# TensorE's order within an attention tile: the value product before the next position tables

### Which function is being tuned?

```python
scores  = einsum('bhqd,bhkd->bhqk', Q, K) * scale
c2p = take_along_axis(einsum('bhqd,shd->bhqs', Q, pos_key) * scale, rel_pos)
p2c = swapaxes(take_along_axis(einsum('bhkd,shd->bhks', K, pos_query) * scale, p2c_pos))
probs = softmax(scores + c2p + p2c)
ctx   = einsum('bhqk,bhkd->bhqd', probs, V)
```

### What does the change do?

In each step of the main loop the call that makes half a table moves from before the value product to behind it. Nothing else changes: no instruction is added or removed, and the other engines' lists are the same.

```diff
                     score(it, t)
                     turn(it, tr)
-                    if half is not None:
-                        generate(it * HPT + g, g, half)
                     n, kb = k // TT, k % TT
                     if kb == 0:
                         pe.wait_ge(copied, at(it * TILES + k + TT))
...
                                      probsT[n % 2][:, kb, :], start=kb == 0, stop=kb == TT - 1)\
                         .then_inc(summed, 1)
+                    if half is not None:
+                        generate(it * HPT + g, g, half)
```

### What does the profiler show before the change?

The page is one execution under the profiler, slowest core; times in us unless marked ns, Lnnn a source line. Parts: engine busy times, 40 slices in busy tenths (PEclk is TensorE's granted clock), DMA queues, the critical chain, the costliest instruction groups (busy, mean ns, idle before and its releaser), DMA issues. The chain is left out here.

```text
span 6581.2 us, 108583 instructions
## 1 busy us (share of the span) xinstructions
PE 5999.4 (91%) x31326; PEld 4233.5 (64%) x31326; DVE 3380.5 (51%) x6637; ACT 2617.2 (40%) x4210; POOL 1655.6 (25%) x1436
## 2 busy tenths in 40 slices
PE   5446999999999999999999966799999999999999
PEld 3343555555555555555555555688888888888888
DVE  3333555555555555555555557555555555555555
ACT  1112444444444444444444411244444444444444
POOL 0002222222222222222222212222222222222222
PEclk7777999999999999999999967799999999999999
DMA  4556777777777777777777743333333333333333
GB/s 112 170 173 213 243 240 242 239 240 239 239 240 239 240 241 238 239 238 239 239 239 241 240 139 113 130 106 120 108 122 106 122 122 106 122 106 120 108 117 112
DMA packets 787841, 1185.51 MB, mean 180 GB/s; under 512 B 46352, under 2 KB 629297, under 8 KB 787692
## 3 DMA queue, kind: packets, MB, share of 16 engines
q1 hardware_dynamic: 513084, 912.41, 44.5%
q10 hardware_dynamic: 274736, 272.86, 12.5%
HBM read 808.88 MB, written 376.25 MB: 180 GB/s over the span
## 5 line engine op out<-in xcount | busy, mean ns | idle before, releaser
L720 ACT ACTIVATE at_probs<-at_scores,at_negmax 128x512 f32<-128x512 f32 x1030 | 743.5, 722 | 1757.0 <-DVE at_negmax L783 1754.9
L783 DVE CUSTOM_DVE_ANT_0 at_scores<-at_bS,at_CS 128x512 f32<-128x512 f32 x1030 | 708.6, 688 | 1297.8 <-PE at_bS L839 1284.4
L875 PE MATMUL at_bX<-at_probsT,at_val 128*32 128x512 f32 (+1 forms) x2048 | 1062.1, 600 | 58.7 <-ACT at_probsT L728 55.0
L839 PE MATMUL at_bS<-at_ident,at_PS 128*128 128x128 f32 x6692 | 1022.1, 291 | 0.0
L839 PEld LDWEIGHTS at_bS<-at_ident,at_PS 128*128 128x128 f32 x6692 | 825.7, 191 | 251.3 <-issue 251.3
L1338 POOL TENSOR_TENSOR ex_wlo<-ex_raw,ex_whi 128x768 fp32r<-128x768 f32 x266 | 492.6, 1853 | 1676.7 <-ACT ex_whi L1365 1676.7
L1381 ACT ACTIVATE ex_hidhi<-ex_hid 128x512 fp32r<-128x512 f32 x528 | 334.0, 633 | 1080.6 <-DVE ex_hid L1402 1060.4
L1396 DVE SCALAR_TENSOR_TENSOR ex_gated<-ex_pu,ex_raw,ex_silu 128x512 f32<-128x512 f32 x528 | 396.6, 751 | 702.8 <-ACT ex_silu L1377 491.9
L834 PEld LDWEIGHTS at_bS<-at_st 64*128 64x128 f32 x1030 | 188.5, 183 | 872.0 <-issue 638.0
L685 POOL TENSOR_TENSOR at_CS<-at_CS,at_tri_val 128x384 f32<-128x384 f32 x259 | 258.5, 998 | 1847.4 <-DMA at_CS<-scrC 1847.3
L1442 PE MATMUL ex_po<-ex_whi,ex_hidhi 128*128 128x256 f32 x2112 | 607.6, 288 | 17.7 <-DVE ex_hidlo L1405 16.4
(11 more groups left out here) (169 smaller groups left out, 8954.5 us busy)
## 6 DMA issues: line engine op xcount, KB each, us to landing
at_CS<-scrC SPq DMA_DIRECT2D x259, 768.0 KB, 4.5
at_PS<-scrP SPq DMA_DIRECT2D x259, 768.0 KB, 6.6
ex_share<-wT SPq DMA_DIRECT2D x267, 512.0 KB, 4.2
scrC<-at_genC ACTq DMA_DIRECT2D x260, 512.0 KB, 3.0
scrP<-at_genP ACTq DMA_DIRECT2D x260, 512.0 KB, 4.1
ex_raw<-in_wexp SPq DMA_DIRECT2D x267, 385.0 KB, 3.1
at_st<-stack SPq DMA_DIRECT2D x260, 192.0 KB, 5.3
at_tab<-tabs SPq DMA_DIRECT2D x260, 128.0 KB, 6.2
```

Of the source, the lines that this page charges most:

```text
L720: nc.scalar.activation(probs[t % 2][:, :], scores[t % 2][:, :], ACT.Exp, bias=negmax[:, qb:qb + 1], scale=-1.0).then_inc(exped, 1)
L783: nc.vector.tensor_tensor_reduce(out=scores[t % 2][:, :], in0=b_S[t % 2][:, :], in1=CS[n % HPT][:, col(qb, 0):col(qb, T)], scale=-SCALE, s ...
L839: mm = nc.tensor.matmul(b_S[t % 2][:, kb * P:(kb + 1) * P], PS[n % HPT][:, c:c + P], ident[:, :], start=False, stop=True, skip_group_check ...
L875: nc.tensor.matmul(b_X[n // 2][r:r + rows, :], val[n // 2][:, kb, DKS * (n % 2):DKS * (n % 2) + rows], probsT[n % 2][:, kb, :], start=kb = ...
```

### What were the times without the change?

| what | value |
|---|---|
| time, median of 3 runs | 6593.64 us (6589.91 to 6604.42) |
| span of the profiled execution | 6581.2 us |
| TensorE matmuls, whole span | 5999.4 us, 91% |
| VectorE, whole span | 3380.5 us, 51% |
| ScalarE, whole span | 2617.2 us, 40% |
| exponentials between 1300 and 3700 us | 762, which is 190.5 heads, 12.60 us each |
| fills (L771) in that stretch | 143.1 + 132.9 + 119.5 + 90.2 us over some 191 heads |

### What happened to the run time?

Run time stayed within half a per cent, up by 0.42%.

The kernel with the change takes 6625.48 us (median of 5 runs, 6610.36 to 6634.49) against 6593.64 us before: the ratio is 1.0042, 95% interval 1.0028 to 1.0056. It is slower, by 28 us as the ratio has it (the two medians lie 32 us apart), and not by the 151 us that were forecast. The profiled execution took 6623.7 us.

The account below looks back on a forecast made before the run. TensorE is busiest, but a chain through ScalarE's copy and VectorE's fill keeps pace; 0.72 us later, less a little from the fill, leaves 0.6 us times 256 heads, 154 us, giving 6745 us, range 6680 to 6805.

Parts of the forecast that it names:

- nothing to spare: Attention, TensorE meeting the probability copy: the product starts 0.20 us after its weight load could have; 40.4 us lost over 191 heads.
- the first half of the tables has room: Attention's first-half position tables: putting the 1.04 us value product ahead of them was claimed to fit, unlike the second half.
- A consumer elsewhere starts 0.29 us after a product's end.: ScalarE's second-half table copy: starts 0.29 us after its product, near 10.79, so copy and fill come 0.72 us later.
- the last table product would end 0.97 us later: Second-half tables on TensorE: about 0.97 us of value product ahead moves the last product's end from 9.53 to 10.50.
- strongest way to not slower: Chain: fill at its shortest saves 0.44 us, semaphore under 0.29 us, time stays 6594 us; within 0.2% given 0.05.
- The change removes no work.: TensorE's list: the value product, 1.04 us, only moves ahead of the tables in two of four tiles.
- The part taken back by the fill: VectorE's fill, 2.54 us average, 2.1 shortest: longer heads move GpSimd's addition out, so 0.6 us is kept of some 0.7.

### Why the prediction had the direction right and the size wrong

The main cause, with its number: the change lengthened the chain from the tables to the next head's first value product, and TensorE's wait there grew from 0.23 to 0.69 us a head; but the same change made TensorE's own list 0.36 us a head shorter, so that only 0.10 us a head, about 26 us in 256 heads, was left of it. The forecast had 0.60 us a head. Of the 0.50 us that it was too high, 0.28 come from a copy that starts sooner after its product than was assumed, and 0.19 from the shorter list, which it had at nothing.

**Which chain.** The prediction held that the second half of the tables, ScalarE's copy of it, VectorE's fill (it writes the constant regions of the tables), the bias, an exponential and the copy of the transposed probabilities lead to the value product that opens the next head, and that this chain had nothing to spare. That was right. Moving the second half alone cost 0.97%, and delaying only ScalarE's copy, with TensorE's order as it was, cost 1.10%. With the fill put behind the next bias, out of the chain, the wait went altogether: 12.34 us a head in the old order and no idle time on TensorE. From the fill's end to the opening product it is 2.02 us before and 1.99 after on average, so there was 0.03 us of room. That the first half of the tables has room was right too: moved alone, it made the kernel 0.48% faster.

**"A consumer elsewhere starts 0.29 us after a product's end."** This step failed. That the last table product would end 0.97 us later was right (1.27 us after the transposes' start before, 2.24 after). But the 0.29 us was read from VectorE's bias, and ScalarE's copy of the second half starts 0.04 us after its product's end, on average over 165 heads. So the copy came not 0.72 us but 0.44 us later after the transposes (1.84 us before, 2.27 after, on average). The kernel before has no row for this time, because there the copy always stood behind an exponential, 0.57 us after its product on average. The prediction named a cost under 0.29 us only as its strongest way to not slower, and kept 0.29 in the sum.

**"The change removes no work."** This step failed as well. No instruction goes, but the weights' shape changes once less in each step with tables. Before, the tables (64 rows by 128 columns) stood between transposes (128x128) and the value product (128x32 or 128x17), and the scores (64x128) followed the value product. After, tables and scores stand side by side. Each change of shape costs TensorE 0.15 to 0.19 us on average, measured with TensorE alone; in the kernel the step went from 2.59 to 2.40 us on average. The Trainium skill states such a rule in "TensorEngine Tiling (Array Packing)", Key Properties: changing the tiling mode, not just the tile, drains TensorE. With the weights' shape taken for the mode, the runs agree: a change of shape cost 0.15 to 0.19 us, and going from one half of the rows to the other in one shape cost nothing (0.12 us for a pair). Two steps of each head gain, and the lists of the kernels show it: 12.37 us before, 12.19 or 12.21 with one half moved, 12.01 with both.

**Where the gain lies.** The first half's gain lies inside the chain, between one opening value product and the tables that lead to the next, so it shortens the head. From the opening value product to the transposes of the second-half step TensorE took 5.52 us before and 5.33 after, 0.19 less, and moving the first half alone made the kernel 0.48% faster. The second half's gain comes behind those tables and only turns into wait while the chain sets the pace.

**The part taken back by the fill.** The prediction gave 0.12 us to a fill that collides less with GpSimd. From the start of its first instruction to the end of its last a fill took 2.32 us before and 2.18 after, 0.14 less: about right in size. The 2.54 us that the prediction gives as its mean is the sum of its four instructions, and each of the last three starts some 0.08 us before the one ahead of it has ended; so 0.22 us could have been saved down to its shortest, and not 0.44. That GpSimd is the cause was not tried by itself, but the traces bear it out: between 1300 and 3400 us every fill of the kernel before met GpSimd work and took 2.10 to 2.99 us, by and large the longer the more it met, while with the fill behind the next bias in the old order 42 fills met none and took 1.00 to 1.01 us.

The sum, by averages over the heads between 1300 and 3400 us of each trace, in us a head. The stretches follow one another from one opening value product to the next, so they add up to the head; "rest" is from the copy to the fill and from the fill to the opening product. Differences of 0.01 are rounding.

| what was changed | copy later | fill | opening product to transposes | rest | head |
|---|---|---|---|---|---|
| whole change | +0.44 | -0.14 | -0.19 | -0.01 | +0.10 |
| second half alone | +0.43 | -0.18 | 0 | -0.01 | +0.24 |
| first half alone | 0 | +0.04 | -0.19 | 0 | -0.14 |
| copy delayed on ScalarE | +0.48 | -0.18 | 0 | -0.02 | +0.28 |

The prediction's sum was 0.72 less 0.12, or 0.60 us. With 0.44 in place of 0.72, 0.14 in place of 0.12, and the 0.19 us that it had not seen, 0.11 is left, and 0.10 was measured.

**What the change is worth without the chain.** With the fill behind the next bias, the old order takes 12.34 us a head and the new one has a list of 11.97; the kernels took 6577.78 and 6512.78 us on one chip. The new order is the better one for TensorE; it was only put where a chain took back more than it gave. With the fill moved and the loads issued earlier, it takes 6439.22 us, 2.44% less than the kernel before on the same chip (interval 2.30% to 2.57%), and TensorE is never idle between 1300 and 3500 us, inside attention.

### What carries over to other kernels?

Reordering an engine's list without touching an instruction can still change its length: on TensorE, count how often the weights' rows or columns change, and put products of one shape side by side. When a list and a chain both nearly set the pace, a gain in the list shows only after the chain has been shortened, so look for the work in the chain that need not be there (here a fill with a deadline almost two heads away). And take the time from a product's end to its consumer from a row with that same consumer, not from another engine's; where there is no such row, let the range cover everything from nothing to the one you have.

### What did the runs show of the hardware?

The time from a product's end to its consumer is not one number, even on one engine. In the kernel after, the second-half copy on ScalarE, ahead of which the program waits for one semaphore, starts 0.04 us after its product's end; the first-half copy, the same instruction behind waits for three, starts 0.17 to 0.26 us after it (166 heads; below 2011.97 to 2012.23). VectorE's bias in the kernel before started 0.22 to 0.39 us after its product. That the number of waits is the reason was not tried by itself.

```profile
2011.57 0.40 PE L823 MATMUL at_bP<-at_tab,at_st 64*128 64x256 f32 x2
2012.23 0.60 ACT L702 ACTIVATE at_genP<-at_bP 128x512 f32<-128x512 f32 x1 [0.65 <-PE at_bP L823]
```

A weight load behind a product of the same shape starts well ahead of its own product, even when both use the same rows. In the kernel after, the scores' load started at 2014.64 while the table product was running until 2014.92 (the profile's modelled end), and the scores followed 0.11 us later. Behind a value product, of another shape, the scores' load of the kernel before started at 2010.43 and the scores at 2010.44:

```profile
2010.43 0.18 PEld L834 LDWEIGHTS at_bS<-at_st 64*128 64x128 f32 x1 [0.84 <-issue]
```

"TensorE: Matmul & The Clock Gate" in the Trainium skill, section The mechanism, lists loads as overlapping running products only when the row groups differ, though it also says that a load into the background weight buffer is pulled ahead. Here the heads of the tables and of the scores sit in the same 64 rows, so by this trace differing row groups are not needed.

The four instructions of a fill take very different times. In the new order with the later fill, a fill took 1.01 us (2024.17 to 2025.18), and but for its first 0.09 us it lay in a stretch from 2024.26 to 2025.61 in which GpSimd did nothing; in the kernel before no fill between 1300 and 3700 us took less than 2.10 us, while six at the start and the end of attention that met no GpSimd work took 1.01. VectorE's rows of that fill, and GpSimd's around it:

```profile
2024.17 0.55 DVE L771 TENSOR_SCALAR at_CS<-at_ones,at_genC 128x128 f32<-128x128 f32 x2
2024.63 0.55 DVE L771 TENSOR_SCALAR at_PS<-at_ones,at_genP 128x256 f32<-128x256 f32 x2
```

```profile
2023.26 1.00 POOL L685 TENSOR_TENSOR at_CS<-at_CS,at_tri_val 128x384 f32<-128x384 f32 x1 [5.85 <-DMA at_CS<-scrC]
2025.61 1.00 POOL L685 TENSOR_TENSOR at_PS<-at_PS,at_tri_val 128x384 f32<-128x384 f32 x1 [1.35 <-DMA at_PS<-scrP]
```
